# Adding two of a duo's products on VectorE before the state-space sum on TensorE

### What is the reference?

```python
dt = jax.nn.softplus(jnp.einsum('blr,ir->bli', ts, dt_proj_w) + dt_proj_b)
dA = jnp.exp(dt[..., None] * A[None, None])
dBx = (dt * uT)[..., None] * Bm[:, :, None, :]
_, hstates = jax.lax.associative_scan(combine, (dA, dBx), axis=1)   # h = dA * h + dBx along the sequence
y = jnp.einsum('blin,bln->bli', hstates, Cm) + D * uT
y = y * jax.nn.silu(gate)
```

### What was edited?

VectorE adds the two products of duos 1 and 5 in place, after the scans of the next duo and once GpSimd has written them; TensorE then sums one product for these two duos instead of two. VectorE's finish of the block before moves from duo 2 to duo 3, and GpSimd's closing of it from duo 3 to duo 4.

```diff
+ADDED = (1, 5)
...
-                pe.wait_ge(hc_ready, g + 1)
-                for i in range(2):
+                if j in ADDED:
+                    pe.wait_ge(added, len(ADDED) * n + ADDED.index(j) + 1)
+                else:
+                    pe.wait_ge(hc_ready, g + 1)
+                for i in range(1 if j in ADDED else 2):
                     mm = pe.matmul(y_ps[:, n % 2, :], id_sb[:, :], hc[g % RING][:, i, :], start=(j == 0 and i == 0),
                                    stop=(j == DUOS - 1 and i == 1))
...
-                    if j == 3 and blk:
+                    if j == 4 and blk:
                         closed(n - 1)
...
                     scan(g)
-                    if j == 2 and blk:
+                    if j - 1 in ADDED:
+                        dve.wait_ge(hc_ready, g)
+                        pair = hc[(g - 1) % RING]
+                        dve.tensor_tensor(pair[:, 0, :], pair[:, 0, :], pair[:, 1, :], ALU.add).then_inc(added, 1)
+                    if j == 3 and blk:
                         finish(n - 1)
```

More of the change, by code:

```diff
@@ L133, in state_space @@
         h_ready, hc_ready, hc_summed = s.sem("h_ready"), s.sem("hc_ready"), s.sem("hc_summed")
-        y_taken, y_done = s.sem("y_taken"), s.sem("y_done")
+        y_taken, y_done, added = s.sem("y_taken"), s.sem("y_done"), s.sem("added")
         res_done, mv_ready, std_ready, norm_done = (s.sem(n) for n in ("res_done", "mv_ready", "std_ready", "norm_done"))
```

### What does the profiler show before the change?

How to read it: one execution, slowest core, us unless ns; L and a number is a source line. 1 busy time by engine, 2 the same in 40 slices (tenths; PEclk the granted TensorE clock), 3 DMA queues, 4 the chain that set the end, 5 groups by cost and what they waited for, 6 DMA issues and landing times. The chain is left out here.

```text
span 4686.9 us, 43707 instructions
## 1 busy us (share of the span) xinstructions
PE 4213.8 (90%) x15383; PEld 2130.0 (45%) x15383; DVE 2396.9 (51%) x3386; ACT 1921.9 (41%) x4143; POOL 1392.4 (30%) x750
## 2 busy tenths in 40 slices
PE   7998999999979999999999999985996997999445
PEld 3654645636534444444444444443653443444222
DVE  5866857757634444444444444442001253666565
ACT  5947939839523333333333333331221111555211
POOL 1843826808622222222222222220332100000000
PEclk9999999999989999999999999996998998999777
DMA  3001001010031111111110111106333201000200
GB/s 120 1 36 46 1 37 45 12 62 1 10 120 44 44 39 33 55 33 33 33 55 33 33 37 42 33 17 249 59 67 97 97 18 75 1 30 10 120 36 18
DMA packets 57472, 226.49 MB, mean 48 GB/s; under 512 B 8176, under 2 KB 9968, under 8 KB 44976
## 3 DMA queue, kind: packets, MB, share of 16 engines
q1 hardware_dynamic: 47088, 202.84, 12.0%
q0 software_dynamic: 8736, 20.45, 2.4%
q10 hardware_dynamic: 1440, 0.45, 0.0%
HBM read 179.15 MB, written 44.56 MB: 48 GB/s over the span
## 5 line engine op out<-in xcount | busy, mean ns | idle before, releaser
L914 POOL TENSOR_TENSOR lat_prob<-lat_prob,lat_inv 128x1024 f32<-128x1024 f32 x256 | 479.5, 1894 | 1345.3 <-DVE lat_inv L950 1345.3
L853 ACT ACTIVATE lat_prob<-lat_score,lat_nmax 128x1024 f32<-128x1024 f32 x256 | 285.3, 1115 | 449.1 <-DVE lat_nmax L945 448.9
L463 DVE TENSOR_TENSOR_SCAN ssm_w_in<-ssm_work,ssm_dbx 128x512 f32<-128x512 f32 x342 | 398.4, 1208 | 110.5 <-issue 85.2
L763 PE MATMUL lat_proj<-lat_probT,lat_kv 128*128 128x512 f32 x1024 | 453.0, 595 | 0.0
L427 POOL TENSOR_TENSOR ssm_w_in<-ssm_w_in,ssm_c_all 128x1024 f32<-128x1024 f32 x171 | 404.5, 2366 | 156.0 <-DVE ssm_w_in L463 154.0
L956 DVE COPY lat_probT<-lat_turned 128x512 f32<-128x512 f32 x256 | 176.8, 691 | 466.2 <-PE lat_turned L799 466.2
L380 ACT ACTIVATE ssm_scaled<-ssm_dtuT,ssm_bT 128x128 f32<-128x128 f32 x1280 | 389.9, 389 | 24.6 <-PE ssm_dbx L256 24.5
L945 DVE TENSOR_REDUCE lat_nmax<-lat_score 128x1 f32<-128x1024 f32 x256 | 301.5, 1219 | 137.0 <-PE lat_score L787 137.0
L393 ACT ACTIVATE ssm_work<-ssm_dt,ssm_a 128x512 f32<-128x512 f32 x512 | 332.3, 711 | 7.9 <-DVE ssm_w_in L463 5.1
L266 PE MATMUL ssm_y<-ssm_w_in,ssm_id 128*128 128x512 f32 x684 | 321.1, 593 | 0.0
L799 PEld LDWEIGHTS lat_turned<-lat_id,lat_prob 128*128 128x128 f32 x2048 | 239.1, 142 | 168.9 <-issue 87.8
(11 more groups left out here) (312 smaller groups left out, 6423.9 us busy)
## 6 DMA issues: line engine op xcount, KB each, us to landing
lat_w_query<-in_lat_query SPq DMA_DIRECT2D x32, 512.0 KB, 3.3
lat_w_rank<-in_lat_rank SPq DMA_DIRECT2D x32, 448.0 KB, 3.2
ssm_c_all<-bc_rows SPq DMA_DIRECT2D x12, 1024.0 KB, 6.7
lat_w_wide<-in_lat_wide SPq DMA_DIRECT2D x32, 384.0 KB, 3.0
lat_fold_o<-folds SPq DMA_DIRECT2D x24, 512.0 KB, 3.6
moe_up_w<-in_moe_up SPq DMA_DIRECT2D x8, 1408.0 KB, 20.2
ssm_w_in<-in_ssm_in SPq DMA_DIRECT2D x5, 2048.0 KB, 7.7
rou_route<-in_route SPq DMA_DIRECT2D x8, 1024.0 KB, 13.7
```

Of the source, the lines that this page charges most:

```text
L463: dve.tensor_tensor_scan(h[g % RING][:, i, :], decay[g % RING][:, i, :], source, 0.0, ALU.mult, ALU.add).then_inc(h_ready, 1)
L763: mm = pe.matmul(out, kv[:, b % 2, k, :], probT[:, h, k, :], start=(k == 0), stop=(k == KT - 1))
L853: act.activation(prob[:, q % 2, h, :], score[:, h, :, :].rearrange("p a n -> p (a n)"), ACT.Exp, bias=nmax[:, q, h:h + 1], accum_out=total ...
L914: pool.tensor_tensor(prob[:, q % 2, h, :], prob[:, q % 2, h, :], inv[:, q, h:h + 1].broadcast_to([P, CTX]), ALU.mult).then_inc(scaled, 1)
```

### What were the times without the change?

| | before |
|---|---|
| time, median of 3 (lowest, highest) | 4689.99 us (4688.23, 4692.52) |
| the profiled execution's own time, its span | 4688.69 us, 4686.9 us |
| TensorE matmul busy over the span | 4213.8 us (90%) |
| VectorE, ScalarE, GpSimd busy over the span | 2396.9, 1921.9, 1392.4 us (51%, 41%, 30%) |
| `dtu` (L431), closing (L408), both 128x512 on GpSimd | mean 1281 and 1271 ns |
| VectorE's finish of a block (L468), 128x512 | mean 724 ns |

### Did it help?

Change in run time: +2.0%.

The changed kernel takes 4783.75 us (median of 4, 4780.01 to 4785.02) against 4689.11 us for the kernel before in the same rounds (4686.17 to 4692.52): a ratio of 1.020, 95% interval 1.0183 to 1.0218. It is 94.6 us slower. The profiled execution's span is 4782.5 us.

What follows compares the result with a forecast made beforehand. TensorE was taken to bound the loop at 23.8 us a block; after the change a VectorE-GpSimd chain of about 24 us plus 2.4 us waited per add gives 28.8, about 140 us more: 4825 us, range 4695 to 4850.

Steps and rivals of the forecast that it cites:

- TensorE bounded the loop: State-space loop: TensorE busy 150 of 150 us, 23.8 us a block; the change removes under 1.9, leaving about 22.
- The prediction's faster outcome: Add slips in ahead of GpSimd's next product, TensorE's pace decides: saves up to 1.3 us a block, near 4650; faster 0.08.
- VectorE would have to wait for GpSimd's late products: Between two scans VectorE waits for products of duos 1 and 5, which follow `dtu` (1.29 us) and the closing (1.27).
- this wait alone would already eat TensorE's gain: VectorE and GpSimd form one chain per half block, about 24 us a block with handoffs; ends near 4700 us.
- the add would wait out the running product: The add, both inputs in SBUF, waits until GpSimd's just-begun next product ends: another 2.4 us for each add.
- a block would take 28.8 us: Chain plus waited-out products: about 28.8 us a block, 5 more than before, about 140 us in all.
- both late products: GpSimd's products of duos 1 and 5, finished late; 28 of the 32 blocks were said to have both.

### Why was the prediction right in its direction and large in its size?

The main cause of the 94.6 us: a VectorE add with both inputs in SBUF and a GpSimd product exclude one another, and 52 of the 64 adds start just behind a product and wait it out, 2.83 us each in place of 0.69. Making GpSimd wait until the add is done, with everything else as in the change, brought every add to 0.69 us and the time from 4784 to 4676 us. Leaving GpSimd free and giving VectorE, in the add's place, an operation that takes one input from PSUM brought 0.69 us and 4675 us. The account for a block in the middle of a batch:

| kernel | us a block | time against before |
|---|---|---|
| before | 23.73 | 1 |
| TensorE sums one product of the two duos, no add (the second product is left out of y) | 21.97 | 0.9889 |
| with the add, GpSimd waits for it | 23.30 | 0.9961 |
| with an operation that has one input in PSUM in the add's place (the second product is left out too) | 23.13 | 0.9961 |
| the change | 27.40 | 1.020 |

So TensorE's shorter sum gives 1.76 us, the add and its place between the two engines take 1.2 to 1.3 back, and the exclusion takes another 4.1 to 4.3.

Point by point:

- That TensorE bounded the loop, and that the change would free under 1.9 us a block there, was right: 1.76 us with the add left out. The prediction's faster outcome, 4650 us, was priced at 1.3 us a block, which its own sum does not give (23.8 less 22 is 1.8).
- That VectorE would have to wait for GpSimd's late products was right: it waited before 52 adds, 64.3 us in all (43.8 + 20.5).
- That this wait alone would already eat TensorE's gain (about 24 us a block, some 4700 us) was wrong. With the exclusion taken away in either way, VectorE still waited for the products, but a block took 23.13 to 23.30 us and the kernel was 0.4% faster than before, near 4675 us. The step added up durations: 2.43 us a product, half of a row of two (the mean of one is 2.37), and 4.7 us for the scans of two duos. In a row behind one another these instructions start earlier than their durations say: GpSimd's products 2.32 us apart (1229.26 to 1231.58 in the changed kernel's timeline) and the scans of one duo and the next 2.24 us apart (1234.41 to 1236.65). That is 0.11 us less for each of the four products and four duos' scans in the sum, about 0.9 us a block, which turns 24 into the 23.1 measured; the sum fits, but no run varied the spacing alone. The sign of this step hung on half a microsecond a block.
- That the add would wait out the running product was right, and so was the reason read from the kernel before, where an operation with two inputs in SBUF took 2.34 us beside GpSimd and 1.23 alone. The size was a little high: a long add took 2.84 - 0.69 = 2.15 us more than a short one, not 2.4, as it began 0.07 us into the product and ended 0.55 us behind it.
- That a block would take 28.8 us was too much for both reasons, 27.40 measured, and it was counted too often. The prediction gave both late products to 28 of the 32 blocks. In the kernel `dtu` follows duo 0 in all blocks of a batch but the last, and the closing follows duo 4 in all but the first, so only 24 blocks have both; in the trace 20 blocks had two long adds and 12 had one. With 3.7 us a block more than before in place of 5, and fewer such blocks, the loss is 95 us and not 135.

So the direction was right by the exclusion, as predicted; without it the kernel became a little faster (4675 to 4676 us), where the prediction's sum gave some 4700 us.

The Trainium skill (SBUF — State Buffer, section SBUF: two separate sides) states that whichever of the two starts first, a VectorE operation with two SBUF inputs or a GpSimd operation that reads SBUF, holds what they share for its whole length, and the other is blocked. The traces agree in both orders: an add that started 0.07 us behind a product ended 0.55 us after it, and a product that started 0.16 us behind an add took 2.72 us in place of 2.36.

### What carries over to other kernels?

Before work is moved to an idle VectorE, look where its inputs lie and what GpSimd does at that moment: a VectorE operation that waits for GpSimd's result started here just when GpSimd had taken up its next instruction (0.06 to 0.10 us behind it), and with two inputs in SBUF it then cost nearly that instruction's length on top of its own (2.15 us beside a product of 2.36). Either let GpSimd wait for it (here one more wait gave back some 110 us) or have one input in PSUM (0.69 us beside the product). And where a chain between two engines is to be compared with a pace that is within a few per cent of it, add up the spacing of starts in the trace, not the durations.

### What did the runs show that was not expected?

A wait that holds an engine back made the kernel faster: GpSimd idle for 0.9 us behind an add, 56 times and 50 us in all, was worth more than 100 us, and turned a change that costs 2.0% into one that gains 0.4%. The long add was also almost fixed in length, 2.81 to 2.85 us in all 52 cases: GpSimd began its next product with no gap at the end of the awaited one, and the add started 0.06 to 0.10 us behind it, so VectorE never came first when it had waited.
